# A decoder's alignment distances computed inside the retention loop, and the retention's weights loaded one block earlier

### Which function is being tuned?

```python
# retention: value scan with a decay per head, times q, layernorm, gate, out projection
q, v = x @ Wq.T, x @ Wv.T                      # x: (4, 1024, 256)
state = decay_scan(v, decay)                   # state[t] = decay * state[t-1] + v[t]
y = layernorm(q * state, ln_gamma, ln_beta) * silu(x @ Wg.T)
x = layernorm(x + y @ Wo.T)
# alignment, per batch: a = ctx (77, 256), b = x (1024, 256)
aa, bb = sum(a * a, -1)[:, None], sum(b * b, -1)[None, :]
D = sqrt(maximum(aa + bb - 2.0 * (a @ b.T), 0.0))     # (77, 1024)
R = dtw_cost(D)                                # R[i,j] = D[i,j] + min(up, left, diagonal)
path = backtrack(R)
expanded[j] += ctx[i] for (i, j) on path
x = layernorm(x + expanded)
x = layernorm(x + fp4_ffn(x))
```

### What was edited?

The loads of the retention's weights move into the last block of the feed-forward ahead of it. The separate stage of the distances goes away. Its work is spread over the retention's steps: in step n the distances of block n-1 are made (the last block's after the loop), squares are made by ScalarE instead of GpSimd, the clamp by ScalarE instead of VectorE, Ln, Exp and the refinement run on two blocks at once for the first three batches and on one for the last two blocks, the refinement has three VectorE operations instead of four, and each batch is stored and loaded back when its distances are ready. All distance blocks use PSUM bank 0, the bank of a projection, where two banks took turns before.

```diff
--- before.py
+++ after.py
@@ -1765,6 +1765,10 @@
             OQ = env.room[:, 0:2 * M0 * P].rearrange("p (u m q) -> p u m q", u=2, m=M0)
             tail = Tail(nc, inner, sem, env, "f0", 2, ps[:, 2, :], scale=s_o, room=env.room[:, 2 * M0 * P:2 * M0 * P + 4 * D])
             with nc.Block() as block:
+                @block.sync
+                def _(sp):
+                    env.retention_raw.load(nc, sp, A)
+
                 @block.vector
                 def _(dve):
                     def to_int(n, u):
@@ -1860,6 +1864,28 @@
 MAGIC4 = 1.5 * 2.0 ** 22
 
 
+class RetentionRaw:
+
+
+
+    def __init__(self, nc, ctx, env):
+        self.W = env.room[:, 10 * D:18 * D].rearrange("p (m k c) -> p m k c", m=CH, k=4)
+        self.lam = ctx.enter_context(nc.sbuf_tensor("r_lam", [P, CH], F32))
+        self.gb = ctx.enter_context(nc.sbuf_tensor("r_gb", [P, 2, CH], F32))
+        self.loaded = ctx.enter_context(semaphores(nc, "r0_"))("loaded")
+
+    def load(self, nc, sp, A):
+        for k, name in enumerate(("Wv", "Wq", "Wg", "Wo")):
+            sp.dma_start(self.W[:, :, k, :], A["L1_attn_" + name].rearrange("(m p) c -> p m c", p=P)).then_inc(self.loaded, 16)
+        with nc.allow_non_contiguous_dma(reason="a column per partition"):
+            for k, name in enumerate(("L1_attn_ln_gamma", "L1_attn_ln_beta")):
+                sp.dma_start(self.gb[:, k, :], A[name].rearrange("(c p) -> p c", p=P)).then_inc(self.loaded, 16)
+            heads = A["L1_attn_decay"]
+            for h in range(16):
+                sp.dma_start(self.lam[16 * (h % 8):16 * (h % 8) + 16, h // 8:h // 8 + 1],
+                             heads[h:h + 1].partition_broadcast(16)).then_inc(self.loaded, 16)
+
+
 def stage_retention(nc, env, A):
 
 
@@ -1867,10 +1893,9 @@
         sem = ctx.enter_context(semaphores(nc, "r_"))
         sb = lambda n, s, d=F32: ctx.enter_context(nc.sbuf_tensor("r_" + n, s, d))
         weights = env.weights
-        W = env.room[:, 10 * D:18 * D].rearrange("p (m k c) -> p m k c", m=CH, k=4)
+        raw = env.retention_raw
+        W, lam, gb = raw.W, raw.lam, raw.gb
         WT = sb("WT", [P, CH, 4, D])
-        lam = sb("lam", [P, CH])
-        gb = sb("gb", [P, 2, CH])
         state = sb("state", [P, CH, BLK])
         y = sb("y", [P, CH, BLK])
         sg = sb("sg", [P, CH, BLK])
@@ -1880,7 +1905,22 @@
         var, rstd = sb("var", [P, 4]), sb("rstd", [P, 4])
         ps = env.banks
         tail = Tail(nc, ctx, sem, env, "r", 4, ps[:, 7, :])
-        loaded, turned, kept = sem("loaded"), sem("wturned"), sem("wkept")
+        turned, kept = sem("wturned"), sem("wkept")
+
+        context = env.room[0:KV, 0:4 * D].rearrange("p (b c) -> p b c", b=B)
+        sq = env.room[:, 4 * D:8 * D].rearrange("p (c n) -> p c n", c=CH)
+        small = env.room[0:KV, 8 * D:10 * D].rearrange("p (b c) -> p b c", b=2)
+        Dr = env.room[0:KV, 10 * D:18 * D].rearrange("p (u n) -> p u n", u=2)
+        cT = sb("cT", [P, CH, B * KV])
+        ones = sb("ones", [P, KV])
+        aa = sb("aa", [KV, B])
+        tiny = sb("tiny", [KV, 1])
+        D2 = env.room[0:KV, 0:4 * D].rearrange("p (u n) -> p u n", u=2)
+        inv = sb("inv", [KV, 2, BLK])
+        GROUPS_D = ((0, 1), (2, 3), (4, 5), (6,), (7,))
+        (ctx_in, set_, ctx_turned, ctx_kept, ctx_parts, squared, sq_done, d_done, clamped, logged, rough, refining, measured, sent) = (
+            sem("e_" + n) for n in ("ctx_in", "set", "ctx_turned", "ctx_kept", "ctx_parts", "squared", "sq_done", "d_done", "clamped",
+                                    "logged", "rough", "refining", "measured", "sent"))
         names = ("projected", "scanned", "y_done", "silu", "y_turned", "st_done", "stats", "vared_", "rooted_", "z_done", "z_turned",
                  "z_kept", "gated", "o_done")
         (projected, scanned, y_done, silu, y_turned, st_done, stats, vared, rooted, z_done, z_turned, z_kept, gated, o_done) = (
@@ -1889,20 +1929,12 @@
         with nc.Block() as block:
             @block.sync
             def _(sp):
-                for k, name in enumerate(("Wv", "Wq", "Wg", "Wo")):
-                    sp.dma_start(W[:, :, k, :], A["L1_attn_" + name].rearrange("(m p) c -> p m c", p=P)).then_inc(loaded, 16)
-                with nc.allow_non_contiguous_dma(reason="a column per partition"):
-                    for k, name in enumerate(("L1_attn_ln_gamma", "L1_attn_ln_beta")):
-                        sp.dma_start(gb[:, k, :], A[name].rearrange("(c p) -> p c", p=P)).then_inc(loaded, 16)
-                    heads = A["L1_attn_decay"]
-                    for h in range(16):
-                        sp.dma_start(lam[16 * (h % 8):16 * (h % 8) + 16, h // 8:h // 8 + 1],
-                                     heads[h:h + 1].partition_broadcast(16)).then_inc(loaded, 16)
+                sp.dma_start(context, A["ctx_1024"].rearrange("b k c -> k b c")).then_inc(ctx_in, 16)
                 weights.load(sp, A)
 
             @block.tensor
             def _(pe):
-                pe.wait_ge(loaded, 16 * 22)
+                pe.wait_ge(raw.loaded, 16 * 22)
                 for k in range(4):
                     for c in range(CH):
                         for m in range(CH):
@@ -1928,6 +1960,32 @@
                 for b in range(B):
                     sp.dma_start(env.D_d[b:b + 1, :].rearrange("o (c x) -> (o c) x", c=GROUP),
                                  env.costs[GROUP * b:GROUP * b + GROUP, :]).then_inc(env.costs_blank, 16)
+
+                def store(b, c0, c1):
+
+                    skewed = env.D_d[b:b + 1, 0:CHUNKS * (SLOTS + 2) * W5].rearrange("o (c s w) -> (o s) c w", s=SLOTS + 2, w=W5)[1:1 + KV]
+                    c2 = min(c1, CHUNKS - 1)
+                    sp.dma_start(skewed[:, c0:c2, :], Dr[:, b % 2, c0 * W5:c2 * W5].rearrange("k (c w) -> k c w", w=W5)).then_inc(sent, 16)
+                    if c1 > c2:
+                        sp.dma_start(skewed[:, c2:c1, 0:S - c2 * W5], Dr[:, b % 2:b % 2 + 1, c2 * W5:S]).then_inc(sent, 16)
+
+                def load(b):
+
+                    sp.dma_start(env.costs[GROUP * b:GROUP * b + GROUP, :],
+                                 env.D_d[b:b + 1, :].rearrange("o (c x) -> (o c) x", c=GROUP)).then_inc(env.costs_in, 16)
+
+                sp.wait_ge(env.costs_blank, 16 * B)
+                for b in range(B - 1):
+                    sp.wait_ge(measured, b + 1)
+                    store(b, 0, CHUNKS)
+                    sp.wait_ge(sent, 32 * (b + 1))
+                    load(b)
+                sp.wait_ge(measured, B)
+                store(B - 1, 0, BLK // W5)
+                sp.wait_ge(measured, B + 1)
+                store(B - 1, BLK // W5, CHUNKS)
+                sp.wait_ge(sent, 32 * (B - 1) + 48)
+                load(B - 1)
 
             @block.vector
             def _(dve):
@@ -1968,6 +2026,32 @@
                         dve.wait_ge(z_kept, CH * n + m + 1)
                         dve.tensor_tensor(zg[:, m, :], zg[:, m, :], sg[:, m, :], ALU.mult).then_inc(gated, 1)
 
+                def refine(g):
+
+                    first, many = GROUPS_D[g][0], len(GROUPS_D[g])
+                    b, u = first // 2, first % 2
+                    squares = D2[:, u:u + many, :]
+                    rough_inv = inv[:, u:u + many, :]
+                    roots = Dr[:, b % 2, u * BLK:(u + many) * BLK].rearrange("k (i n) -> k i n", i=many)
+                    dve.wait_ge(rough, g + 1)
+                    if 2 <= b and u == 0:
+                        dve.wait_ge(sent, 32 * (b - 1))
+                    step = Steps(dve, refining, 2, g)
+                    step.then(dve.tensor_tensor(roots, squares, rough_inv, ALU.mult))
+                    step.then(dve.scalar_tensor_tensor(out=rough_inv, in0=roots, scalar=-1.0, in1=rough_inv, op0=ALU.mult, op1=ALU.mult))
+                    dve.scalar_tensor_tensor(out=roots, in0=rough_inv, scalar=3.0, in1=roots, op0=ALU.add, op1=ALU.mult).then_inc(measured, 1)
+
+                def split_context(half):
+
+                    step = Steps(dve, ctx_parts, 4, half)
+                    rows, parts = context[:, 2 * half:2 * half + 2, :], env.ctx3[:, 2 * half:2 * half + 2, :, :]
+                    if half == 0:
+                        dve.wait_ge(ctx_in, 16)
+                    step.then(dve.tensor_copy(parts[:, :, 0, :], rows))
+                    step.then(dve.tensor_tensor(small, rows, parts[:, :, 0, :], ALU.subtract))
+                    step.then(dve.tensor_copy(parts[:, :, 1, :], small))
+                    step.then(dve.tensor_tensor(parts[:, :, 2, :], small, parts[:, :, 1, :], ALU.subtract))
+
                 scan(0, 0)
 
                 def step(n, half, last):
@@ -1975,6 +2059,8 @@
                     if not last:
                         scan(n + 1, 1 - half)
                     gate(n)
+                    if n in (3, 5, 7):
+                        refine((n - 3) // 2)
                     weights.quantise(dve, 2 * n)
                     for t in range(6):
```

(131 more changed lines are left out.)

### Where does the old version spend its time?

How to read it: one execution, slowest core, us unless ns; L and a number is a source line. 1 busy time by engine, 2 the same in 40 slices (tenths; PEclk the granted TensorE clock), 3 DMA queues, 4 the chain that set the end, 5 groups by cost and what they waited for, 6 DMA issues and landing times. The chain is left out here.

```text
span 2306.7 us, 29212 instructions
## 1 busy us (share of the span) xinstructions
PE 1854.9 (80%) x8960; PEld 1077.2 (47%) x8960; DVE 1643.4 (71%) x3955; ACT 1117.3 (48%) x3019; POOL 622.3 (27%) x953
## 2 busy tenths in 40 slices
PE   6699999999976499999899998978875010399997
PEld 3244444444434266666644434754441000267675
DVE  4677868767822278888655977647876688689996
ACT  1366666666662256565435965421115432244543
POOL 5023232141110012122101610432333000167775
PEclk8799999999998799999999998989987555699999
DMA  8416154063002600000000000012002000100000
GB/s 198 60 41 100 29 83 84 2 109 59 2 1 90 205 1 1 1 1 1 1 1 0 1 0 0 0 56 47 1 1 57 17 0 0 35 10 17 14 17 19
DMA packets 57019, 78.63 MB, mean 34 GB/s; under 512 B 21294, under 2 KB 46245, under 8 KB 53157
## 3 DMA queue, kind: packets, MB, share of 16 engines
q1 hardware_dynamic: 54553, 76.43, 15.5%
q10 hardware_dynamic: 2316, 0.40, 0.1%
HBM read 49.31 MB, written 27.10 MB: 33 GB/s over the span
## 5 line engine op out<-in xcount | busy, mean ns | idle before, releaser
L540 DVE TENSOR_REDUCE nm<-banks 128x1 f32<-128x512 f32 (+3 forms) x608 | 368.9, 656 | 144.8 <-PE banks L734 119.2
L480 ACT ACTIVATE PT<-banks 128x512 f32<-128x512 f32 (+3 forms) x768 | 345.1, 493 | 206.4 <-PE banks L747 193.1
L747 PE MATMUL banks<-Qs,Ks 99*128 99x512 bf16 (+3 forms) x768 | 249.2, 331 | 24.9 <-DMA Qs<-nmT 14.5
L1724 PE MATMUL banks<-XT,wguT 128*128 128x512 f32 x576 | 253.6, 603 | 8.5 <-ACT room L1716 5.1
L730 PE MATMUL banks<-Ks,Qs 96*128 96x512 bf16 (+3 forms) x768 | 235.7, 338 | 19.9 <-DVE nm L540 11.0
L1177 ACT ACTIVATE Pr<-banks,nmx 128x77 f32<-128x77 f32 x512 | 158.7, 328 | 86.7 <-DVE nmx L1049 86.4
L412 POOL TENSOR_SCALAR_AFFINE_SELECT PT<-PT 128x512 f32<-128x512 f32 x128 | 81.2, 635 | 392.0 <-ACT PT L480 392.0
L1724 PEld LDWEIGHTS banks<-XT,wguT 128*128 128x128 f32 x576 | 111.3, 194 | 148.7 <-issue 133.1
L762 PE MATMUL banks<-PT,V 128*32 128x512 f32 (+3 forms) x1536 | 164.1, 499 | 0.1
L747 PEld LDWEIGHTS banks<-Qs,Ks 99*128 99x128 bf16 x768 | 73.5, 98 | 187.1 <-ACT PT L480 122.3
L2542 PE MATMUL banks<-wguT,h_xqT 128*128 128x352 f32 x512 | 159.2, 464 | 0.1
(11 more groups left out here) (365 smaller groups left out, 3807.2 us busy)
## 6 DMA issues: line engine op xcount, KB each, us to landing
parts_d<-part SPq DMA_DIRECT2D x96, 128.0 KB, 2.4
Qs<-parts_d SPq DMA_DIRECT2D x96, 128.0 KB, 5.2
Ks<-parts_d SPq DMA_DIRECT2D x16, 384.0 KB, 9.7
vw_d<-room SPq DMA_DIRECT2D x32, 154.0 KB
VW<-vw_d SPq DMA_DIRECT2D x4, 1152.0 KB
X<-in_x_dram SPq DMA_DIRECT2D x4, 1024.0 KB, 10.6
Ks<-parts_d SPq DMA_DIRECT2D x16, 256.0 KB, 6.3
out_dram<-vt_xo SPq DMA_DIRECT2D x32, 128.0 KB, 1.7
```

The costliest lines, as they stand in the source:

```text
L480: act.activation(PT[:, K % 3, h, 0:n], scores_at(G, k, h)[:, 0:n], ACT.Exp, scale=HD0 ** -0.5).then_inc(exp_done, 1)
L540: dve.tensor_reduce(out, a, AX.X, ALU.max, negate=True).then_inc(s_maxed, 1)
L747: mm = pe.matmul(o[:, 0:q1 - q0], Ks[0:ROWSM, G % NG, h, j * P:(j + 1) * P], Qs[0:ROWSM, G % NG, h, q0:q1], start=True, stop=True)
L1724: mm = pe.matmul(ps[:, m, :], env.wguT[:, c, k, m * P:(m + 1) * P], env.XT[:, c, BLK * b:BLK * b + BLK], start=c == 0, stop=c == CH - 1)
```

### What were the times without the change?

| | kernel before |
|---|---|
| times of three runs | 2308.52, 2313.62, 2318.31 us |
| profiled execution | 2308.38 us, span 2306.7 us |
| PE (matmul) busy | 1854.9 us, 80% |
| DVE busy | 1643.4 us, 71% |
| ACT busy | 1117.3 us, 48% |
| POOL busy | 622.3 us, 27% |
| mean granted clock of TensorE | 0.909 |

### What happened to the run time?

New time over old: 0.9836, so faster.

The changed kernel took 2275.07 us (median of four runs, 2272.85 to 2280.08) against 2313.86 us (four runs, 2308.52 to 2318.31). The ratio is 0.9836, with a 95% interval of 0.9809 to 0.9863: 38.8 us less. The profiled execution took 2280.08 us.

A forecast was written before the change was run, and what follows sets the result against it. The prediction took the kernel as one chain, the retention's steps bound by TensorE and VectorE together. Gains of 53 us less costs of 26 gave 27 us off 2313.6: 2286 us, 8 times in 10 between 2272 and 2300.

The forecast's parts named there:

- the distances left the end's path: Behind the retention's steps: 53 us from last XT copy to last root become 13.5 us, a gain of 39.5.
- the last block's matmuls: Behind the retention's last step: eight distance matmuls, 3.8 us at full clock to 7.5 at half, taken as 5.
- The early loads: Ahead of the retention: weights loaded a block earlier remove nearly all of TensorE's 13.07 us wait, a gain of 11.5 us.
- The last store: After the last root: 8.8 us up to the reload; half the batch leaves earlier, a gain of 2 us.
- what the retention's steps pay: In the retention's steps: added matmuls, refinements and context split cost 26 us in sum.
- the matmuls of the distances: Ahead of the output projection: about 2 us in each of seven steps and 3 more in the last, 16 us.
- the refinements on VectorE: In three retention steps: two blocks refined, 4.1 us each, of which 2 hide behind the later projection; 6 us.
- splitting the context: After step 0 of the retention: the split costs 4 us.
- VectorE's two terms: In the retention's steps: refinements cost 6 us and the context's split after step 0 costs 4 us.
- ScalarE's work hides: In the retention's steps: squares, clamps and table loads fit into ScalarE's idle 17 us of a step.
- a clock that might have fallen: In the retention's last step: the matmuls cost 3 us more if the clock has fallen.
- The way to the other side: In seven steps nothing hides, some 11.5 us each: 80 us against 53, about 2341 us; chance of slower 0.03.

### Why was the prediction right, and which term was off?

**The main cause, forecast rightly: the distances left the end's path.** Before, the distances of all eight blocks followed the last step and took 53.0 us from the last copy of XT to the last root; now only the last block's remain, beside the roots of the block before, which ScalarE makes while TensorE works on the last: 13.2 us. Moving all of that work behind the steps again, in its new form, took that stretch to 72.8 us and the kernel to 2325.28 us against 2275.07. So the gain is the overlap and not a cheaper way to make distances. The prediction put the rest behind the steps at 13.5 us and the gain at 39.5; it was 39.9. That it came so near is in part luck. The sum took 5 us for the last block's matmuls, between the two clocks; they took 5.0 in this execution, but in the kernels with other parts of the change cut, which leave this block as it is, the same stretch was 14.1 to 14.8 us.

**The early loads: right in kind, 2 us too high.** The prediction took 11.5 us off TensorE's wait of 13.07 us for the weights of the retention. The wait fell by exactly that, to 1.57 us. But the gain up to the first variance (the first operation of GpSimd in a step) was 9.3 us. With the loads alone it was 9.4, and that kernel took 2299.23 us against 2312.44; the further 4 us of that difference are not explained by these loads, and stretches with the same work vary by as much between executions. The rest of the 11.5 us was given back by the clock: the 24 rows of TensorE's first projections took 12.7 us instead of 10.5, and the first five or six of them ran at half the clock. The windows of TensorE and the clock after, from the start of the transposes (length, PE busy, PEld, DVE, ACT, POOL, clock, DMA share, GB/s), and of the kernel before over its first projections:

```profile
1547.50:1549.90 2.40, 1.18 (x6) 0.78 (x4) 1.58 (x3) 0.00 (x0) 0.00 (x1) 0.50 1.06 329
1549.90:1552.00 2.10, 2.06 (x3) 1.06 (x4) 0.00 (x0) 1.28 (x1) 2.10 (x1) 0.50 0.97 329
1552.00:1554.00 2.00, 2.00 (x3) 0.79 (x3) 0.27 (x1) 0.00 (x0) 2.00 (x1) 0.50 0.93 338
1554.00:1556.00 2.00, 2.00 (x5) 0.76 (x4) 1.12 (x2) 0.00 (x0) 1.17 (x5) 0.92 0.84 185
```

```profile
1553.50:1557.00 3.50, 3.42 (x8) 1.63 (x9) 1.22 (x1) 1.28 (x1) 3.46 (x1) 1.00 0.70 222
1557.00:1560.00 3.00, 3.00 (x8) 1.33 (x7) 1.91 (x2) 0.00 (x0) 1.55 (x3) 1.00 0.54 112
```

Before, the projections began at 1553.58 at the full 2.4 GHz; after, those from 1549.94 to about 1554.2 ran at 1.2 GHz. The kernel with the loads alone shows 12.64 us for the same 24 entries, so this comes with the early loads and not with the distances.

**The last store: right in kind, too small, and for another reason.** The prediction gave 2 us to half of the last batch leaving early. From the last root to the reload, the time was 5.0 us less. With the last batch stored whole it still took only 4.7 us instead of 8.8; the larger part came from the third batch's reload, which before was issued 0.36 us ahead of the last store and is now issued 11 us or more ahead. Where it was issued 1.4 us ahead, in the kernel with the early loads alone, the last store took 7.3 us.

**The term that was mis-sized: what the retention's steps pay.** The prediction had 26 us: 16 for the matmuls of the distances (its own terms, seven times 2 and 3 more, make 17), 6 for the refinements on VectorE, 4 for splitting the context into the three parts that a later stage needs. Measured, between the starts of the variance on GpSimd in consecutive steps, the seven intervals between the eight steps grew from 144.4 to 159.9 us and the rest of the last step by 0.3. Of the 15.5 us in the intervals the split made 4.4 and the refinements 5.5 (with them cut to 64 elements, so that most roots are left out, the intervals summed to 154.4). The other 5.7 are put down to the matmuls: with these cut to one per block as well, so that the distances are left out, the intervals from the third on lost 5.8 us and the second gained 1.7 at a lower clock. VectorE's two terms were about right, and so was that ScalarE's work hides: with both cuts, and all of ScalarE's work left in, five of the seven intervals were back at their old times within 0.2 us. The matmuls were the error, 6 us for 16, for three reasons:

- The sum took two rows of 1.88 us as 3.8 us, less a wait of 1.83. The rows overlap: after, TensorE's products start 1.7 us apart, and from the transposes of z (the normalised product) to the output projection the third interval shows 4.30 us against 2.86, which is 1.4 and not 2. It lengthened the third interval by 1.35 us and the seventh by 1.49. The rows after, and below them those before:

```profile
1615.19 1.04 PE L2237 MATMUL banks<-ident,r_z 128*128 128x128 f32 x8
1616.06 1.88 PE L2214 MATMUL banks<-XT,r_cT 128*77 128x512 f32 x4
1617.78 1.88 PE L2216 MATMUL banks<-room,r_ones 128*77 128x512 f32 x4
1619.49 3.62 PE L2246 MATMUL banks<-r_WT,r_zg 128*128 128x256 f32 x16
```

```profile
1612.56 1.04 PE L2070 MATMUL banks<-ident,r_z 128*128 128x128 f32 x8
1615.42 3.72 PE L2075 MATMUL banks<-r_WT,r_zg 128*128 128x256 f32 x16 [1.83 <-DVE r_zg L1969]
```

- In the second interval the matmuls cost nothing (20.21 us against 20.50). Without them it is not the old interval that comes back: with one matmul it took 21.91, and with all of them behind the steps 22.17.
- In the last step the prediction added 3 us for a clock that might have fallen. There the step grew by 0.3 us, and the output projection ran at the full clock:

```profile
1729.94 2.82 PE L2214 MATMUL banks<-XT,r_cT 128*77 128x512 f32 x4
...
1732.60 1.88 PE L2216 MATMUL banks<-room,r_ones 128*77 128x512 f32 x4
...
1734.31 3.62 PE L2246 MATMUL banks<-r_WT,r_zg 128*128 128x256 f32 x16
```

Before it stood in the timeline as follows:

```profile
1717.66 6.52 PE L2075 MATMUL banks<-r_WT,r_zg 128*128 128x256 f32 x16 [1.59 <-DVE r_zg L1969]
```

TensorE has no projections for a next step in the last one, and before it reached the output projection after a wait; now the distances fill that wait, and the projection takes 3.62 us instead of 6.52. In the two kernels with the early loads and no distances in the steps it took 5.49 and 5.64 us, and the end of the step (last variance to last copy of XT) 18.54 instead of 19.60; against these the step grew by 1.4 us and not by 0.3. The distances and the refinement run side by side there: the same end took 16.9 us with both cut, 19.9 with only the matmuls cut, 20.1 with only the refinement cut and 19.9 with both whole. Each costs 3 us by itself, and the two together no more.

**The sum.** 54.2 us of gains (39.9, 9.3 and 5.0) against 53 forecast, and 15.9 us of costs against 26, give 38.3 us where 27 were forecast; so the time was 11 us below the predicted one. The way to the other side, in which matmuls, clamps, squares, table loads and refinements would chain through one bank at 11.5 us a step, did not happen: the intervals grew by 2.2 us on the mean.

### What carries over to other kernels?

A stage that runs alone behind a loop is worth moving into it even where the loop's two busiest engines are at 84% (17.3 of 20.5 us): here 53 us became 13 for 16 us of longer steps. Price the added work by start-to-start times in the trace and by the wait it falls into, engine by engine; work on the idle engine (ScalarE, 3.5 of 20.5 us) cost nothing. Where a store follows right behind a large transfer in the same queue, look at that neighbour before cutting the store in halves. And cut more than one thing at a time before adding up costs: here the matmuls seemed free with whole refinements (159.95 us against 159.90) and were worth 4.1 us with short ones (154.41 to 150.27).

### What did the runs show of the hardware that was not expected?

**Less work on TensorE ahead of a wait made the step slower.** In the second interval between two variances of the retention every kernel with all distance matmuls took 20.21 us at a granted clock of 1.00 (the changed kernel, the one with the last batch whole, the one with short refinements). With one matmul per block it took 21.9 us at 0.92 (twice), and with none, but with the split of the context ahead of it, 22.17 at 0.85. Without the split there was no such dip: 20.50 us in the kernel before and 20.49 with the early loads alone, both at 1.00. TensorE in the kernel with all distance work behind the steps, where it waited 3.52 us for the gate:

```profile
1585.70 1.09 PE L2232 MATMUL banks<-ident,r_z 128*128 128x128 f32 x8 [2.14 <-DVE r_z L2021]
1590.32 5.68 PE L2239 MATMUL banks<-r_WT,r_zg 128*128 128x256 f32 x16 [3.52 <-DVE r_zg L2027]
1595.84 3.60 PE L2186 MATMUL banks<-XT,r_WT 128*128 128x512 f32 x8
```

The projection behind the wait took 5.68 us where it takes 3.65 at the full clock. The Trainium skill, TensorE: Matmul & The Clock Gate, "What's actually happening", says that the clock gate gives 1.2 GHz to an idle array and 2.4 GHz to a busy one; these rows agree. A shorter distance block therefore saves nothing by itself in this loop: with one matmul per block the seven intervals sum to 159.95 us, with all of them to 159.90.

The wait alone does not decide it. In the fifth interval the kernel with the early loads alone has no distance work, like the kernel before, and in both TensorE waits 2.18 us for the gate; the projection behind took 3.72 us before and 5.41 here:

```profile
1648.19 5.41 PE L2091 MATMUL banks<-r_WT,r_zg 128*128 128x256 f32 x16 [2.18 <-DVE r_zg L1985]
```

That interval grew from 20.33 to 22.02 us, and what set it off is not shown.

**The full clock came later after a short wait than after a long one.** After 13 us of idling the transposes began at 1548.65 and the projections at 1553.58 already had the full clock, 4.9 us later; after 1.6 us of idling the transposes began at 1545.03 and the projections reached it only at about 1554.2, 9.2 us later. In the kernel with the loads alone the transposes began at 1537.77 and the window from 1542 to 1546 still had a granted clock of 0.50. Why the onset is later was not tried.

**A table load on ScalarE.** It took 1.28 us in every kernel, and the next activation began 0.01 us behind it (Ln at 1744.04 after the load from 1742.75). The Trainium skill, ScalarE: Activation LUTs, "What ACT_TABLE_LOAD costs", gives about 1.28 us for the load and about 1.38 us for a drain; the trace of the kernel with all distance work behind the steps shows the first and, after a square that had just ended at 1742.73, not the second. For this switch the measured 1.3 us from the square's end to Ln decide.
